# A four-layer kernel: in the norm of layer 3, GpSimd takes the gate multiply and three of eight normalizations

**Profiler page.** How to read it: one execution, slowest core, us unless ns; L and a number is a source line. 1 busy time by engine, 2 the same in 40 slices (tenths; PEclk the granted TensorE clock), 3 DMA queues, 4 the chain that set the end, 5 groups by cost and what they waited for, 6 DMA issues and landing times. The chain is left out here.

```text
span 2122.9 us, 46082 instructions
## 1 busy us (share of the span) xinstructions
PE 1834.7 (86%) x16678; PEld 1210.5 (57%) x16678; DVE 1355.8 (64%) x3973; ACT 1210.2 (57%) x2525; POOL 472.7 (22%) x555
## 2 busy tenths in 40 slices
PE   4887994569579999999999999998892589999988
PEld 3565993349446655555555555565782244445457
DVE  7784225633457777777777777775666467777625
ACT  1564555336347777777777777774234126666653
POOL 0462555345401212221200000000464200000000
PEclk7898996779799999999999999999996559999989
DMA  4412773248640000000000000011684233223001
GB/s 152 124 41 93 257 266 135 91 142 285 212 98 9 12 12 12 13 13 12 12 2 2 2 2 2 2 61 50 223 270 139 85 98 103 76 96 121 7 1 40
DMA packets 119967, 178.91 MB, mean 84 GB/s; under 512 B 16312, under 2 KB 76832, under 8 KB 119296
## 3 DMA queue, kind: packets, MB, share of 16 engines
q1 hardware_dynamic: 107680, 153.23, 22.3%
q0 software_dynamic: 10912, 22.53, 3.2%
q10 hardware_dynamic: 1152, 0.22, 0.1%
HBM read 68.97 MB, written 45.72 MB: 54 GB/s over the span
## 5 line engine op out<-in xcount | busy, mean ns | idle before, releaser
L2090 ACT ACTIVATE t_p<-t_p,t_low 128x512 f32<-128x512 f32 x512 | 370.5, 724 | 198.9 <-DVE t_low L2156 193.5
L2156 DVE CUSTOM_DVE_ANT_0 t_p<-bank,L_skewed 128x512 f32<-128x512 f32 x512 | 333.2, 689 | 201.9 <-PE bank L1975 201.5
L2507 ACT ACTIVATE alibi_p<-pair 128x1024 f32<-128x1024 f32 (+1 forms) x192 | 168.1, 884 | 126.2 <-PE pair L2394 125.9
L1992 PEld LDWEIGHTS pair<-ident,t_p 64*128 64x128 f32 x4096 | 168.3, 138 | 78.6 <-issue 60.2
L2250 POOL COPY t_wide<-t_inverse 128x512 f32<-128x512 f32 x64 | 39.4, 615 | 708.1 <-DVE t_inverse L2172 708.1
L2566 DVE CUSTOM_DVE_ANT_0 alibi_junk<-bank,alibi_later 128x512 bf16<-128x512 f32 (+1 forms) x256 | 150.6, 623 | 65.1 <-PE bank L2406 62.3
L1992 PE MATMUL pair<-ident,t_p 64*128 64x64 f32 x4096 | 177.8, 224 | 1.4 <-ACT t_p L2090 0.3
L1975 PE MATMUL bank<-t_k_hi,t_q_hi 64*128 64x512 f32 x512 | 140.4, 538 | 3.7 <-DVE t_low L2156 3.7
L1942 PE MATMUL pair<-t_hT,L_wo 64*128 64x512 f32 x256 | 134.1, 604 | 0.9 <-DVE t_hT L2179 0.8
L2406 PE MATMUL bank<-alibi_k_aug,alibi_q_aug 32*128 32x512 f32 (+1 forms) x256 | 102.4, 523 | 33.1 <-DMA alibi_k_aug<-aug_k 15.4
L1938 PE MATMUL bank<-L_wv,xnT 64*128 64x512 f32 x240 | 125.4, 602 | 0.0
(11 more groups left out here) (583 smaller groups left out, 4572.5 us busy)
## 6 DMA issues: line engine op xcount, KB each, us to landing
L0moe_w<-L_packed SPq DMA_DIRECT2D x43, 578.0 KB
L2moe_w<-L_skewed SPq DMA_DIRECT2D x43, 450.0 KB, 3.3
L1moe_w<-L_packed SPq DMA_DIRECT2D x27, 578.0 KB, 3.5
alibi_q_aug<-aug_q SPq DMA_DIRECT2D x8, 1024.0 KB, 7.3
alibi_k_aug<-aug_k SPq DMA_DIRECT2D x8, 1024.0 KB, 7.4
L_skewed<-bias_table SPq DMA_DIRECT2D x16, 448.0 KB, 9.5
slots<-g SPq DMA_DIRECT2D x3, 1560.0 KB, 9.5
L1norm_rows<-answers SPq DMA_DIRECT2D x8, 512.0 KB, 4.4
```

Of the source, the lines that this page charges most:

```text
L1992: ins = nc.tensor.transpose(turn_ps[r][:, at:at + HALF], p[rows[r], u % RING, j * P:(j + 1) * P], k.ident[rows[r], rows[r]])
L2090: nc.scalar.activation(p[:, u % RING, :], p[:, u % RING, :], ACT.Exp, bias=low[:, u % 16:u % 16 + 1], scale=-1.0, accum_out=sums[:, n % 2, ...
L2156: nc.vector.tensor_tensor_reduce(out=p[:, u % RING, :], in0=score_ps[h][:], in1=skewed[:, (n % PAIRS) * 2 + h, start:start + SEQ], scale=- ...
L2507: nc.scalar.activation(p[:, u % P_RING, :, 0:w], flip_ps[u % 2][:, :, 0:w], ACT.Exp).then_inc(expd, 1)
```

**Old kernel.**

| | before |
|---|---|
| time, median of 3 (lowest, highest) | 2125.24 us (2122.04, 2135.64) |
| the profiled execution's own time | 2124.66 us |
| its span in the trace | 2122.9 us |
| granted TensorE clock, mean | 0.919 |
| PE / DVE / ACT / POOL busy, share of the span | 86% / 64% / 57% / 22% |
| first pass of layer 3's norm, 1619.5 to 1643.0 us: DVE / ACT / POOL busy | 22.86 / 14.39 / 9.48 us |

**Reference program.**

```python
g  = share0 * answers[..., 0, :] + share1 * answers[..., 1, :]
s  = s * silu(g)
x  = x + s
m  = mean(x, axis=-1)
v  = var(x, axis=-1)
xn = (x - m) / sqrt(v + 1e-5)      # then turned for the attention's matmuls
```

**Patch.** GpSimd now multiplies `s` by the gate ahead of its addition, so that VectorE no longer does. VectorE takes the statistics of a sequence two rounds after its sum, where it was one (`LAG`). After the refinement of the inverse root, GpSimd normalizes sequences 2, 5 and 7, and VectorE the other five; TensorE waits for the engine that normalizes the sequence. All this holds for layer 3's norm alone (`aided`).

```diff
--- before.py
+++ after.py
@@ -453,7 +453,8 @@
         rooted, chain, normed = st.sem("rooted"), st.sem("chain"), st.sem("normed")
         turned, moved, scored, read = st.sem("turned"), st.sem("moved"), st.sem("scored"), st.sem("read")
         routed, lifted, router_placed, gate_turned = (st.sem(n) for n in ("routed", "lifted", "router_placed", "gate_turned"))
-        decayed = st.sem("decayed")
+        decayed, refined, pool_normed = st.sem("decayed"), st.sem("refined"), st.sem("pool_normed")
+        aided = top == 2 and not based
         root, newton, rstd = (st.sb(n, [P, k.NT]) for n in ("root", "newton", "rstd"))
         stat, mv = st.sb("stat", [P, RING, TPS, 6]), st.sb("mv", [P, k.NT, 2])
         gate = st.sb("gate", [P, RING, TPS, P])
@@ -488,6 +489,19 @@
             def _(pool):
                 bias.make(pool)
 
+        LAG = 2 if aided else 1
+        POOL_ROWS = (2, 5, 7) if aided else ()
+        DVE_ROWS = [b for b in range(NB) if b not in POOL_ROWS]
+
+        def normalize(eng, ops, b, done):
+            if keep is None and b >= RING:
+                eng.wait_ge(turned, b - RING + 1)
+            for t in range(TPS):
+                tile = b * TPS + t
+                ins = ops.tensor_scalar(xn(b, t), k.x[:, tile, :], mv[:, tile, 0:1], rstd[:, tile:tile + 1],
+                                        ALU.subtract, ALU.mult)
+            ins.then_inc(done, 1)
+
         def xn(b, t):
             return keep[:, b * TPS + t, :] if keep is not None else xg[:, b % RING, t, :]
 
@@ -505,10 +519,17 @@
             for b in range(NB):
                 if based and b + 2 < NB:
                     first_half(b + 2)
+                if aided:
+                    pool.wait_ge(gated, b + 1)
+                    nc.gpsimd.tensor_tensor(tiles(k.s, b), tiles(k.s, b), gate[:, b % RING], ALU.mult).then_inc(scaled, 1)
                 pool.wait_ge(scaled, b + 1)
                 if x_again:
                     pool.wait_ge(k.x_in[b], 32)
                 nc.gpsimd.tensor_tensor(tiles(k.x, b), tiles(k.x, b), tiles(k.s, b), ALU.add).then_inc(added, 1)
+            if aided:
+                pool.wait_ge(refined, 1)
+                for b in POOL_ROWS:
+                    normalize(pool, nc.gpsimd, b, pool_normed)
 
         @block.scalar
         def _(act):
@@ -600,27 +621,24 @@
             for b in range(NB):
                 if top == 2 and b + 1 < NB:
                     second_half(b + 1)
-                scale(b)
-                if b >= 1:
-                    measure(b - 1)
-                if b >= 2:
-                    collect(b - 2)
-            measure(NB - 1)
-            collect(NB - 2)
+                if not aided:
+                    scale(b)
+                if b >= LAG:
+                    measure(b - LAG)
+                if b >= LAG + 1:
+                    collect(b - LAG - 1)
+            for b in range(NB - LAG, NB):
+                measure(b)
+                collect(b - 1)
             collect(NB - 1)
             if bias:
                 bias.sum_slopes(dve)
             dve.wait_ge(collected, NB)
             dve.wait_ge(rooted, 1)
             inverse_root(nc, Link(dve, chain), rstd[:], root[:], mv[:, :, 1], newton[:])
-            for b in range(NB):
-                if keep is None and b >= RING:
-                    dve.wait_ge(turned, b - RING + 1)
-                for t in range(TPS):
-                    tile = b * TPS + t
-                    ins = nc.vector.tensor_scalar(xn(b, t), k.x[:, tile, :], mv[:, tile, 0:1], rstd[:, tile:tile + 1],
-                                                  ALU.subtract, ALU.mult)
-                ins.then_inc(normed, 1)
+            dve.sem_inc(refined, 1)
+            for b in DVE_ROWS:
+                normalize(dve, nc.vector, b, normed)
             if E:
                 for h in range(2):
                     dve.wait_ge(scored, (h + 1) * HALF)
@@ -631,7 +649,10 @@
         @block.tensor
         def _(pe):
             def turn_rows(b):
-                pe.wait_ge(normed, b + 1)
+                if b in POOL_ROWS:
+                    pe.wait_ge(pool_normed, POOL_ROWS.index(b) + 1)
+                else:
+                    pe.wait_ge(normed, DVE_ROWS.index(b) + 1)
                 if b >= 3:
                     pe.wait_ge(moved, b - 2)
                 turn(nc, turn_ps[b % 3], [xn(b, t) for t in range(TPS)], k.ident).then_inc(turned, 1)
```

**Estimate beforehand.** The prediction took VectorE to bound the stretch from 1619.6 to 1653.9 us, with TensorE waiting. It summed +3.2 us (first loop) and +0.5 us (normalizing) to about +4 us, predicting 2128 us, range 2121 to 2135.

**Outcome.**

| | before | after |
|---|---|---|
| time, median of 20 runs each (lowest, highest) | 2122.6 us (2116.04, 2135.64) | 2131.55 us (2124.29, 2156.74) |
| the profiled execution's own time / its span | 2124.66 / 2122.9 us | 2128.51 / 2126.8 us |
| from the first weighted sum to the first projection of the attention | 36.02 us | 43.82 us |
| of that, first pass (first sum to last collected statistics) | 24.30 us | 30.37 us |
| of that, second pass (first normalization to first projection) | 9.98 us | 11.60 us |

What follows compares the result with a forecast made beforehand.

Steps and rivals of the forecast that it cites:

- No change in the sense of 1%, 2128 us, 2121 to 2135: Whole kernel: about +4 us, 0.2%, predicted at 2128 us; chance 0.95 within 1%, 0.02 faster, 0.03 slower.
- both terms of the sum: Layer 3's norm: 3.2 us lost in the first loop plus 0.5 us lost in the normalizing, about +4 us.
- The sums and GpSimd's operations exclude each other; 2 x 0.92 + 1.14 = 3.0 us: First loop: GpSimd's two operations mostly exclude VectorE's four weighted sums, so a sequence needs at least 3.0 us.
- A sequence then needs some 3.2 us, which loses 3.2 us in all: First loop: with handovers a sequence takes some 3.2 us against 2.80 us, so 8 x 0.4 = 3.2 us lost.
- At best the loop gains 0.3 us a round, 2.4 us: First loop: GpSimd's two operations take 2.4 to 2.5 us a sequence before waits, gaining at best 2.4 us.
- Normalizing on GpSimd takes 1.0 to 1.6 us a sequence, perhaps 0.5 us lost: Normalizing: GpSimd's four small tiles take 1.0 to 1.6 us; with exclusion 8.2 to 10 us, perhaps 0.5 us lost.
- These operations too exclude VectorE's: Normalizing: if GpSimd's and VectorE's normalizations exclude each other, 8.2 to 10 us in all against 8.28 us, no gain.
- the gain of up to 2 us that was hoped for: Normalizing: moving three of eight sequences to GpSimd, undisturbed, would gain up to 2 us at the end.

**Why the prediction was right, and where it was not.**

The main cause of the 8.5 us is that each of GpSimd's two operations on a sequence holds up one of VectorE's weighted sums, as long as the sums read both of their inputs from SBUF: beside an operation one sum of 128x128 took 1.08 or 1.33 us, with none beside it 0.34 us. The first pass became 6.07 us longer. With one input of the sums moved to PSUM and all else of the change left as it is, four sums took 1.09 us instead of 2.87 us and the first pass 22.6 us instead of 30.4 us; the same move in the kernel before took only 1.4 us off. The second cause, 1.6 us in the second pass, is that GpSimd needs 0.79 us for a 128x128 normalization and VectorE 0.26 us; with the three normalizations alone handed over, that pass took 11.62 us instead of 9.98 us.

The Trainium skill states the first of these, in "SBUF — State Buffer", section "Who interferes with whom": a VectorE instruction with two SBUF inputs contends with a GpSimd instruction that reads SBUF, and one with at most one SBUF input, outside the two-port modes, does not. The traces agree with both halves: beside GpSimd's operations four sums took 2.87 us with both inputs in SBUF, and 1.09 us with one of them in PSUM.

Point by point:

- *No change in the sense of 1%, 2128 us, 2121 to 2135.* This held: 2131.55 us, a ratio of 1.004. The direction was right as well. But the difference was forecast as about 4 us, and the measured 8.5 us (4.7 to 12.1) lies above it, as both terms of the sum came out too small. That the total is only 3.6 us off is partly luck: it was counted from the 2125.24 us of three runs, and twenty gave 2122.6 us. The two terms, 3.2 and 0.5 us, also give 2129 us from there and not 2128.
- *The sums and GpSimd's operations exclude each other; 2 x 0.92 + 1.14 = 3.0 us.* The mechanism was right, and 3.0 us is nearly what four sums take beside the two operations, 2.87 us. It had been read from one row of the kernel before, in which four sums took 2.06 us beside one addition.
- *A sequence then needs some 3.2 us, which loses 3.2 us in all.* This step was mis-sized. It took the 3.0 us for the whole round, as though the statistics ran under GpSimd's operations. VectorE works in program order: after the sums come 0.98 us until the next sums start (statistics and their collection), and 2.87 + 0.98 = 3.85 us is the round that was measured. The statistics would not have collided with GpSimd (in the kernel before they took 0.86 us beside its addition and 0.87 us without it), but they run exactly while GpSimd waits 1.41 us for the next gate. The first pass lost 6.07 us instead of 3.2.
- *At best the loop gains 0.3 us a round, 2.4 us.* The gain of a round was right, but not the total. With the collision taken away by the PSUM input, a round took 2.39 us with the handover of the multiply and 2.67 us without it, and the last sums were done 3.0 us earlier (14.76 against 17.76 us after the first began). But two sequences' operations of GpSimd were then still to come, and the rest of the pass took 8.0 instead of 5.1 us; 0.13 us of gain was left.
- *Normalizing on GpSimd takes 1.0 to 1.6 us a sequence, perhaps 0.5 us lost.* The term was mis-sized. GpSimd took 3.1 to 3.4 us a sequence (four of 0.786 us when alone, 3.33 us beside VectorE), two to three times the estimate, which had been scaled from a copy of 512 columns in 0.615 us. The operation that subtracts and multiplies by two values per partition took 0.786 us for 128 columns, so the copy said little about it. The second pass lost 1.62 us, because the last of the three sequences was ready 2.0 us after everything else.
- *These operations too exclude VectorE's.* They hardly do: sixteen of VectorE's normalizations took 4.45 us beside GpSimd, where sixteen took 4.14 us alone (half of 8.28). These 0.3 us would not have cost the pass the gain of up to 2 us that was hoped for; GpSimd's slowness did.

"GPSIMD Engine Reference" of the Trainium skill, section "Engine selection", says that GpSimd is about two times slower for elementwise operations with two inputs, and that those with one input run "roughly line-rate". The gate multiply, with two inputs, took GpSimd 1.18 us and VectorE 0.68 us, not far from the first. For the normalization, which reads one tensor and two values per partition, the trace differs: 0.786 us against VectorE's 0.26 us, and the measurement decides.

What stays open: with the three normalizations alone handed over, the kernel took 8.3 us more (3.4 to 13.1), though the time from the first weighted sum to the first projection grew by only 1.9 us. In its profiled run another 1.6 us were lost just behind, where the first projections ran at a granted clock of 0.53 instead of 1.00; but the kernel before with one input of the sums in PSUM shows such a loss too, 1.5 us, without being slower. Of the twelve runs with the normalizations alone, the longer ones have the lower mean clock (the shortest, 2118.64 us, 0.922; the longest, 2145.83 us, 0.908). What lowers the clock in some runs is not shown. The changed program with all work put back was level (+0.4 us, -4.7 to 5.5), so the new semaphores do not explain all of it. The parts add up from the first sum to the first projection (6.26 us with the multiply and the later statistics alone, 1.91 us with the normalizations alone, together 8.17 us; the whole 7.80 us) and not in the times (10.0 + 8.3 = 18.3, whole 8.5 us), which speaks for scatter; it is not shown. In the eight profiled runs, the part ahead of the first sum took between 1615.6 and 1620.1 us and the part behind the first projection between 461.9 and 475.7 us. The later turn of the statistics was not run alone either; it is in the 6.26 us of the multiply.

**What to carry to other kernels.**

Before handing an elementwise operation from VectorE to GpSimd, look at what VectorE runs meanwhile: here its sums with two SBUF inputs stood still beside GpSimd's two-input operations, and the profile counted that as busy. Write down one round of each engine in program order, with its waits; the longest round sets the pace. Work is only hidden if its place in the order falls where the other engine is at work. Then count what the slower engine still has to do when the last round of the other is over. Where ScalarE makes one of the inputs anyway, try letting it write to PSUM: here that ended the standing still, and was worth 1.4 us without any handover, to which the handover of the multiply added nothing in the stretch (-1.42 against -1.41 us, from the first sum to the first projection). Size GpSimd's share of a job by a row of the same operation on GpSimd, or make it so small that it is not the last to finish.

**What was not expected of the hardware.**

Kernels that run the same instructions after the norm still differ there by some microseconds. The profiled run of the whole change with one input of the sums in PSUM took 2131.81 us, where the median of that kernel was 2121.8 us. The windows view of its run, for a stretch between two matmuls of the attention, with the granted TensorE clock as the third number from the end:

```profile
2013.56:2056.42 42.86, 41.69 (x484) 21.20 (x485) 2.89 (x9) 23.69 (x30) 0.00 (x0) 0.64 0.00 1
```

The stretch between the same two matmuls in the kernel before:

```profile
2014.36:2046.95 32.59, 31.43 (x484) 16.86 (x485) 2.89 (x9) 23.19 (x30) 0.00 (x0) 0.90 0.01 2
```

TensorE took 42.86 us for these 484 matmuls at a mean clock of 0.64, and 32.59 us at 0.90. In both runs it had been idle for about a quarter of the 4 us from 2012 to 2016 us (busy 2.93 and 3.21 us), and its clock then fell from the upper of its two levels (2.4 GHz) to the lower (1.2 GHz); it stayed there until about 2046 us in the one run and until about 2024 us in the other. Why it stayed longer in the one is not shown. From the first projection to the end the former run took 475.7 us (1654.41 to 2130.1) and the latter 467.3 us. Such a drop is as large as the whole effect studied here, which is why the stretch in the trace tells more of it than the total of one run.
